# Delta rule output two segments later in every queue, and the scans' row copies behind the last decay of a state

## What was changed

In the scans, the copy of the next state's row moves in ACT's queue from before the first decay of a state to behind its last decay. In the delta rule's `mix` stage, the turning of the output (PE), its copy out of PSUM (ACT), the product with Wo (PE) and the addition to the stream (DVE) each come two segments later; ACT's square root comes one segment later. No instruction is added or removed.

```diff
@@ selective_scan, scalar queue @@
                 copy_b(0)
                 for i, (n, c) in enumerate(units):
-                    if c == 0 and n + 1 < STATES:
-                        copy_b(n + 1)
                     if i >= NB:
                         act.wait_ge(k.sem("scanned"), i - NB + 1)
                     nc.scalar.activation(decay[:, i % NB, :].rearrange("p (b s) -> p b s", s=SEQ)[:, :, 1:],
                                          delta[:, c, cols].rearrange("p (b s) -> p b s", s=SEQ)[:, :, 1:], ACT.Exp,
                                          scale=neg_a[:, c, n:n + 1]).then_inc(k.sem("decay_ready"), 1)
+                    if c == chunks - 1 and n + 1 < STATES:
+                        copy_b(n + 1)
@@ delta_tiles, tensor queue, mix @@
                     yield
                     yield
                     yield
+                    yield
+                    yield
                     wait("out_ready", 1)
```

## What the kernel has to compute

```python
# selective scan: levels 1 (256 channels) and 3 (512 channels), 16 states
h = exp(delta_t * A) * h + delta_t * B_t * x_t      # for each state n
y_t = sum_n h[n] * C_t[n]
y = y + x * D
# delta rule, level 2: 4 heads of 64, chunks of 32 tokens, then the output
wts = softmax(gate_mlp(hidden, mean|ms_out|, mean|delta_out|, mean|v|))
o = wts[0] * ms_out + wts[1] * delta_out + wts[2] * v
o = o * rsqrt(mean(o * o) + 1e-5) * o_norm_w
out = o @ Wo                                         # added to the stream x
```

## Baseline

| what | value |
|---|---|
| median of 3 runs | 3095.65 us (3093.58 to 3100.72) |
| profiled execution, own time | 3086.22 us |
| its span | 3084.4 us |
| PE busy | 2160.1 us (70%) |
| DVE busy | 2126.4 us (69%) |
| ACT busy | 1118.5 us (36%) |
| POOL busy | 857.4 us (28%) |
| granted TensorE clock, mean | 0.835 of full speed |

### Its profile

The page is one execution under the profiler, slowest core; times in us unless marked ns, Lnnn a source line. Parts: engine busy times, 40 slices in busy tenths (PEclk is TensorE's granted clock), DMA queues, the critical chain, the costliest instruction groups (busy, mean ns, idle before and its releaser), DMA issues. The chain is left out here.

```text
span 3084.4 us, 42263 instructions
## 1 busy us (share of the span) xinstructions
PE 2160.1 (70%) x15028; PEld 1456.0 (47%) x15028; DVE 2126.4 (69%) x5404; ACT 1118.5 (36%) x2319; POOL 857.4 (28%) x616
## 2 busy tenths in 40 slices
PE   5577767776675789856657468888885776566656
PEld 3455555554453667622125247447774552111144
DVE  4999999999744556558864857754443255999931
ACT  2344333344333244343321246423332344333234
POOL 2223222222130300024410022064320141798800
PEclk9788888888777789976778679989996898798878
DMA  4111111111100054300000023000002000000000
GB/s 167 56 57 65 61 57 58 55 66 55 48 20 30 3 199 168 124 37 0 0 1 9 0 99 105 24 1 1 1 1 70 28 1 28 1 0 0 0 1 14
DMA packets 41657, 131.97 MB, mean 43 GB/s; under 512 B 4336, under 2 KB 10608, under 8 KB 35568
## 3 DMA queue, kind: packets, MB, share of 16 engines
q1 hardware_dynamic: 41456, 129.36, 11.3%
HBM read 82.16 MB, written 47.19 MB: 42 GB/s over the span
## 5 line engine op out<-in xcount | busy, mean ns | idle before, releaser
L2847 POOL TENSOR_TENSOR sub_drive<-sub_delta_u,xn_tok 128x512 f32<-128x512 f32 x192 | 360.3, 1905 | 129.9 <-ACT xn_tok L2828 99.7
L2816 PE MATMUL banks<-sub_state_out,ident 128*128 128x512 f32 x384 | 276.3, 815 | 153.9 <-DVE sub_state_out L2867 152.7
L2857 DVE TENSOR_TENSOR_SCAN sub_state<-sub_decay,sub_drive 128x512 f32<-128x512 f32 x192 | 328.5, 1713 | 44.5 <-ACT sub_decay L2836 35.0
L984 DVE MATCH_REPLACE8 sub_topk_work<-sub_topk_best,sub_topk_work 128x256 f32<-128x256 f32 x896 | 356.6, 410 | 0.0
L977 DVE MAX8 sub_topk_best<-sub_topk_work 128x8 f32<-128x256 f32 x896 | 312.9, 412 | 0.0
L1030 POOL TENSOR_TENSOR sub_probs<-sub_probs,sub_topk_work 128x1024 f32<-128x1024 f32 x32 | 75.5, 2360 | 583.1 <-ACT sub_topk_work L605 583.1
L2816 PEld LDWEIGHTS banks<-sub_state_out,ident 128*128 128x128 f32 x384 | 76.5, 240 | 323.2 <-DVE sub_state_out L2867 321.4
L482 PE MATMUL banks<-fold,sub_own_out 128*128 128x64 f32 x64 | 21.8, 443 | 210.4 <-DVE sub_own_out L655 210.4
L863 PE MATMUL banks<-ctx_feat,weights 128*128 128x256 f32 x512 | 149.4, 445 | 10.8 <-ACT weights L904 10.8
L2836 ACT ACTIVATE sub_decay<-sub_delta,sub_neg_a 128x504 f32 x192 | 128.8, 711 | 59.1 <-DVE sub_state L2857 59.1
L870 PE MATMUL banks<-weights,ctx_feat 128*128 128x512 f32 x256 | 131.9, 642 | 11.3 <-ACT weights L904 11.3
(11 more groups left out here) (561 smaller groups left out, 5299.1 us busy)
## 6 DMA issues: line engine op xcount, KB each, us to landing
kv<-weights SPq DMA_DIRECT2D x144, 256.0 KB, 2.0
sub_kv_pairs<-kv SPq DMA_DIRECT2D x32, 1024.0 KB, 6.3
kv<-weights SPq DMA_DIRECT2D x16, 512.0 KB, 2.6
sub_kv_pairs<-kv SPq DMA_DIRECT2D x16, 512.0 KB, 3.5
ctx_feat<-in_ctxT SPq DMA_DIRECT2D x1, 4096.0 KB, 15.4
sub_kv_pairs<-kv SPq DMA_DIRECT2D x16, 256.0 KB, 3.8
sub_ctx_rows<-in_ctx SPq DMA_DIRECT2D x1, 4096.0 KB, 15.6
weights<-in_w SPq DMA_DIRECT2D x1, 3771.0 KB, 20.4
```

The costliest lines, as they stand in the source:

```text
L984: step(nc.vector.match_replace(work[:, g % 2, i, :], best[:, i, :], src[:, i, :], NEG))
L2816: nc.tensor.matmul(k.banks[:, c, :], k.ident[:, :], part[:, i % NP, :], start=(n == 0), stop=(n == STATES - 1)).then_inc(k.sem("parts_used ...
L2847: nc.gpsimd.tensor_tensor(drive[:, i % ND, :], du[:, c, cols], brow[:, n % (AHEAD + 1), :], ALU.mult).then_inc(k.sem("drive_ready"), 1)
L2857: nc.vector.tensor_tensor_scan(state[:, i % NS, :], decay[:, i % NB, :], drive[:, i % ND, :], 0.0, ALU.mult, ALU.add).then_inc(k.sem("scan ...
```

## Timing with the edit

Change in run time: -1.7%.

The kernel with the change took 3046.64 us (median of 4 runs, 3044.22 to 3049.07), the kernel before 3098.18 us (median of 4 runs, 3093.58 to 3104.67). The ratio is 0.9832, with a 95% interval of 0.9811 to 0.9854: 45 to 59 us less. The prediction was 3056 us, between 3041 and 3075.

A forecast was written before the change was run, and what follows sets the result against it. DVE was taken as the limit in layer 4's scan, held up by ACT, with PE waiting in the delta rule. 3095.65 - 33 (layer 4) - 7 (delta rule) = 3055.7, so 3056 us; range 3041 to 3075 us.

The forecast's parts named there:

- The first step: Layer 4's scan: ACT's copy waits 4.40 us for PE's row ahead of the first decay; DVE idles 24.7 us for decays.
- The second step: Layer 4's scan: 64 units at the early pace of 2.15 us take 138 us instead of 174, 36 less, counted as 33.
- the discount of 3 us: Layer 4's scan: 33 us counted instead of 36, since at PE's lower clock rows may reach POOL a little late.
- The third step: Layer 10's scan: four chunks a state already keep about 2.15 us a unit, so no gain.
- The way that the prediction saw to a slower kernel: Layer 10: copy behind four decays reaches POOL late, 32 states lose 1.5 us each, 3104 us; chance of slower 0.04.
- The fourth step: Delta rule: PE's 2.72 us wait and the 1.91 us Wo product move behind the last step; 7 us gained.
- the 1.1 us a tile: Delta rule: gain for each of six tiles with a solve beside, as the Wo product then precedes the next tile's opening.
- the predicted sum: Whole kernel: 33 us from layer 4's scan and 7 us from the delta rule, off 3095.65 us.

## Afterwards

### Why the prediction was right

The time lay in the range and the direction was right. The main cause of the outcome is the copy's wait in ACT's queue in layer 4's scan: that stage went from 188.0 to 152.1 us, which is 35.9 of the 47.1 us that the three touched stages lost in the profiled executions. With the scans' part alone the kernel took 39 us less (30 to 48), and this stage 150.4 us.

The first step was that ACT stood at the copy of a row that PE had not yet spread, with decays behind it in its queue that needed no row, and that DVE idled 24.7 us for them. That was right. With the copy left in its old place and the row spread one unit earlier, the stage took 152.0 us as well and the wait for decays was gone. So ACT's standing at a late row was the cause, and moving the copy is one of two cures. The prediction did not count on one thing that came with it: PE's granted clock, 0.64 and 0.76 over the stage's two passes before, was 0.85 and 0.87 with either cure. A low clock delays the row too, but no run shows what the rise was worth.

The second step took the gain from the pace of the stage's first units, 36 us and 33 after a discount, and not from the idle time of 24.7 us. That was right too, and the size was good: 35.9 us. DVE's scans ran at 2.15 to 2.18 us a unit, their sum fell from 117.7 to 107.5 us, and the discount of 3 us for rows that reach POOL late was not needed: POOL waited for a row 3 times apart from the two passes' starts, and DVE never waited for such a drive.

Why the idle time undercounts, which the prediction left open, can be read from the traces. A scan that runs beside no drive takes 1.21 us. These are two units of layer 4 in the kernel before:

```profile
1400.27 1.28 POOL L2847 TENSOR_TENSOR sub_drive<-sub_delta_u,xn_tok 128x512 f32<-128x512 f32 x1 [2.46 <-ACT xn_tok L2828]
1400.84 1.80 DVE L2857 TENSOR_TENSOR_SCAN sub_state<-sub_decay,sub_drive 128x512 f32<-128x512 f32 x1 [1.37 <-ACT sub_decay L2836]
...
1402.72 1.29 POOL L2847 TENSOR_TENSOR sub_drive<-sub_delta_u,xn_tok 128x512 f32<-128x512 f32 x1 [1.16 <-DVE sub_state L2857]
1403.14 1.95 DVE L2857 TENSOR_TENSOR_SCAN sub_state<-sub_decay,sub_drive 128x512 f32<-128x512 f32 x1
```

The first drive ends at 1401.55 and its scan at 1402.64, 1.09 us later; the second pair stands 1.08 us apart at its ends. A scan and a drive take turns. POOL's one drive waited for the late row and the next for a freed buffer, and each began 0.4 to 0.6 us ahead of a scan and held it up by 0.6 to 0.7 us; in a steady alternation it is 0.45 us. With drives of half the width the scans took 1.21 us in layer 4 and the stage 126.7 us, which shows that the drive's time is in the scan's. The Trainium skill, page "SBUF — State Buffer", section "Who interferes with whom", says that a VectorE (DVE) instruction with two inputs in SBUF contends with a GpSimd (POOL) instruction that reads SBUF, and calls the pair of ports that they share an exclusive lock. The trace agrees: the scans end 1.07 to 1.09 us behind the drive's end, however long they are recorded.

The third step gave layer 10 nothing, since it already ran at about 2.15 us a unit. That was right: 290.0 us before and 290.6 us after. The way that the prediction saw to a slower kernel, a copy behind four decays that reaches POOL late, did not come about; after the change DVE waited there for POOL only at the start of the two passes.

The fourth step was the delta rule. There PE waited 2.72 us for the output to be ready, and this wait and the product with Wo stood ahead of the last step of the tile being solved; two segments later they stand behind it. The mechanism was right and the size too small: 7 us, where the stage lost 11.8 us in the profiled executions (300.8 to 289.0), and 10.5 us with this part alone. The term that was mis-sized is the 1.1 us a tile. It was near for a tile whose clock stayed the same: the one tile after the change that still ran at a granted clock of 0.95 took 32.52 us, 1.3 less than before. But the three tiles behind it ran at 1.00 and took 31.17 us where the tiles before took 33.83, 2.66 less. The count took durations as they stood in the trace of before, the product with Wo at 1.91 us, and that product ran at a lowered TensorE clock: in the 5.6 us behind PE's wait the granted clock was 0.70 of full speed, between its levels of 1.2 and 2.4 GHz. After the change the product took 1.13 us. With five matrix products that nobody uses, put into PE's idle time ahead of the unchanged wait, the clock stayed at 1.00 and the tile took 32.25 us. So of a tile's 2.66 us, 1.6 are the clock's and 1.1 the order's. The Trainium skill, page "TensorE: Matmul & The Clock Gate", section "HAM oscillation — how this bites in real kernels", says that waits between groups of matrix products, there for a DMA, lower the clock, so that the next group starts slow. The trace agrees, with 1.00 ahead of the wait and 0.70 behind it.

The stage as a whole did not gain six times 2.66 us, since other tiles gained less and the rest of the stage behind the last tile's opening took 81.4 us where it had taken 79.9. With the unused products and the old order the stage took 289.1 us, as short as with the change, so over the whole stage no run shows a gain of the order beyond what the clock gives back.

By the timed runs the predicted sum was 40 us against 51.5 us measured (45 to 59), so it was too small. The traces give 35.9 us to layer 4 (33 predicted) and 11.8 to the delta rule (7 predicted), and account for 47.1 us in the three touched stages; whether the other 4 us are noise of the medians or something else stays open.

### What to carry to other kernels

In a queue that is served in order, look for a wait that stands ahead of work that does not need it, and for the engine that then idles at a third place: here a copy of 0.58 us, waiting 4.4 us, held up the decays and with them DVE. Two cures gave the same stage, moving the copy back (152.1 us) and making its input earlier (152.0 us). Size such a change by a stretch of the same trace that already runs without the wait, for it holds the follow-on effects that an idle time leaves out; and where PE waits in the middle of dense work, look at the granted clock behind the wait before taking the durations there as given. To tell the clock's share of a gain from the order's, fill the idle time with unused work and leave the order alone, and compare whole stages as well as single tiles.

### What the runs showed of the hardware

- DVE's scan and POOL's drive exclude each other: 1.21 us for a scan alone, 1.66 beside drives in steady alternation, 1.80 and 1.95 when the drive began first, ending 1.07 to 1.09 us behind the drive wherever a drive's end could be read. One pair in alternation takes 2.15 us. The recorded duration of a DVE instruction therefore holds its blocked time, and is no measure of its own work.
- The busy time of POOL rose from 857.4 to 900.8 us with the same instructions: drives recorded at 1.28 or 1.29 us where POOL stood idle before them are recorded at about 2.15 us when they queue back to back beside the scans. A busier POOL meant a faster kernel here.
- Work that nobody uses made the kernel before faster: five products a tile (ten instructions, 2.32 us together), placed in PE's idle time, kept the granted clock at 1.00 where it had been 0.70, and the kernel took 4 to 14 us less; the stage with the filler took 289.1 us where it had taken 300.8.
- The same matrix products ran at a higher granted clock once a stage had fewer stalls: in layer 4's scan it was 0.64 and 0.76 over the two passes while rows came late, and 0.85 and 0.87 when DVE no longer idled for the decays behind them.
